# Values of two key heads in one product, 128 columns wide

**Profiler page.** How to read it: one execution, slowest core, us unless ns; L and a number is a source line. 1 busy time by engine, 2 the same in 40 slices (tenths; PEclk the granted TensorE clock), 3 DMA queues, 4 the chain that set the end, 5 groups by cost and what they waited for, 6 DMA issues and landing times. The chain is left out here.

```text
span 1732.5 us, 26909 instructions
## 1 busy us (share of the span) xinstructions
PE 1479.0 (85%) x8683; PEld 986.3 (57%) x8683; DVE 1234.9 (71%) x2834; ACT 796.2 (46%) x1384; POOL 1156.9 (67%) x1023
## 2 busy tenths in 40 slices
PE   4799899999999999999999999989976646544994
PEld 3355556666555655555755657888853313313994
DVE  6976766666776666776677644666469998996774
ACT  2146444335445345544344443535466766532441
POOL 3277677677777577777577754465667565877774
PEclk7599999999999999999999999999978878675997
DMA  6253343323331311312212203024466454533336
GB/s 176 60 109 75 77 96 74 86 59 92 83 86 39 84 37 38 74 44 64 53 38 58 55 13 91 7 65 114 113 171 158 124 140 126 135 113 115 91 94 176
DMA packets 129234, 151.72 MB, mean 88 GB/s; under 512 B 15828, under 2 KB 88928, under 8 KB 128713
## 3 DMA queue, kind: packets, MB, share of 16 engines
q1 hardware_dynamic: 121928, 135.40, 32.4%
q0 software_dynamic: 7168, 14.62, 2.7%
HBM read 65.56 MB, written 34.21 MB: 58 GB/s over the span
## 5 line engine op out<-in xcount | busy, mean ns | idle before, releaser
L879 DVE CUSTOM_DVE_ANT_0 ring<-ring,mask 128x128 f32<-128x128 f32 (+7 forms) x512 | 384.5, 769 | 196.9 <-PE ring L733 131.0
L983 ACT ACTIVATE prob<-ring 128x512 f32<-128x512 f32 x576 | 317.2, 598 | 300.6 <-PE ring L750 299.2
L1033 POOL TENSOR_TENSOR acc<-acc,prob 128x512 f32<-128x512 f32 x263 | 336.4, 1279 | 88.3 <-ACT prob L983 67.2
L766 PE MATMUL ps_o<-prob,v 128*64 128x256 f32 x2304 | 281.6, 386 | 0.8 <-issue 0.7
L749 PE MATMUL ring<-x,k 128*128 128x512 f32 x576 | 263.9, 458 | 5.4 <-ACT prob L983 5.4
L750 PE MATMUL ring<-x,k 128*128 128x512 f32 x576 | 227.1, 394 | 0.0
L766 PEld LDWEIGHTS ps_o<-prob,v 128*64 128x64 f32 x2304 | 154.3, 137 | 97.6 <-issue 30.8
L1030 POOL TENSOR_TENSOR acc<-prob 128x512 f32<-128x512 f32 x139 | 178.0, 1281 | 44.9 <-ACT prob L983 43.4
L3073 POOL TENSOR_TENSOR hc<-st,m_crep 128x1024 f32<-128x1024 f32 x64 | 149.7, 2341 | 77.9 <-DVE st L2759 67.7
L1004 POOL TENSOR_TENSOR other<-other,sin 128x512 f32<-128x512 f32 x96 | 122.3, 1274 | 88.7 <-DVE ring L852 88.6
L749 PEld LDWEIGHTS ring<-x,k 128*128 128x128 f32 x576 | 107.9, 187 | 90.1 <-issue 57.0
(11 more groups left out here) (427 smaller groups left out, 3051.5 us busy)
## 6 DMA issues: line engine op xcount, KB each, us to landing
x<-other SPq DMA_DIRECT2D x256, 128.0 KB, 2.3
x_rep<-u_mem SPq DMA_DIRECT2D x64, 512.0 KB, 4.6
x<-rot SPq DMA_DIRECT2D x128, 128.0 KB, 2.3
sorted_in<-zeros SPq DMA_DIRECT2D x3, 1548.0 KB, 10.4
e_sorted<-sorted_in SPq DMA_DIRECT2D x18, 258.0 KB, 3.2
sorted_out<-e_hid SPq DMA_DIRECT2D x18, 256.0 KB, 2.4
slots_in<-zeros SPq DMA_DIRECT2D x2, 2192.0 KB, 13.6
c_rows<-slots_in SPq DMA_DIRECT2D x16, 274.0 KB, 3.0
```

Of the source, the lines that this page charges most:

```text
L766: mm = e.matmul(ps_o[s * D:(s + 1) * D, qb % 2 * 2 * P:(qb % 2 + 1) * 2 * P], v[g % 2][:, kb, :], prob[i % NPROB][:, s * 2 * P:(s + 1) * 2 ...
L879: e.tensor_tensor_reduce(ps, ps, mask, 1.0, -3.0 * NEG, ALU.add, ALU.min, neg_m[g % 2][:, c, h, qb % QPC:qb % QPC + 1]).then_inc(s1_max.se ...
L983: e.activation(prob[i % NPROB][:, :], banks(("s2",) + key, BANK), ACT.Exp, scale=-1.0).then_inc(s2_exp.sem, 1)
L1033: e.tensor_tensor(total[:, :], total[:, :], tile[:, :], ALU.add).then_inc(summed.sem, 1)
```

**Old kernel.**

| | before |
|---|---|
| median of 3 (lowest, highest), us | 1735.3 (1734.79, 1736.23) |
| the profiled execution's own time, us | 1734.22 |
| its span in the profile, us | 1732.5 |
| TensorE (PE) busy, us | 1479.0 (85%) |
| VectorE (DVE) busy, us | 1234.9 (71%) |
| ScalarE (ACT) busy, us | 796.2 (46%) |
| GpSimd (POOL) busy, us | 1156.9 (67%) |
| mean granted clock of TensorE | 0.923 |

**Computes.**

```python
h = _layernorm(x, axis=-1) * (1 + ca) + sa
x = x + ga * _L0_attn_ref(h, Wq, Wk, Wv, Wo)
# in _L0_attn_ref:
q = (hidden_states @ Wq).reshape(b, s, H, D).transpose(0, 2, 1, 3)
k = (hidden_states @ Wk).reshape(b, s, HKV, D).transpose(0, 2, 1, 3)
v = (hidden_states @ Wv).reshape(b, s, HKV, D).transpose(0, 2, 1, 3)
...
scores = jnp.einsum('bkgqd,bkpd->bkgqp', qg, k) * scale
scores = jnp.where(causal, scores, jnp.float32(-1e+30))
probs = jax.nn.softmax(scores, axis=-1)
out = jnp.einsum('bkgqp,bkpd->bkgqd', probs, v).reshape(b, H, s, D)
...
return out @ Wo
# after it: an expert layer, then modulation, selective scan, expert layer with capacity
```

**Patch.** The values are made in even turns only, for key heads g and g+1 together: each product moves 128 columns of wv, over the same stationary tile of h_t. The work of such a turn is cut into two steps of four token tiles each (V_AT, at 0.45 and 0.65 of the turn, where the single step stood at 0.55); each step fills one bank and is followed by two ScalarE copies, one for each key head. The value buffers are three instead of two. To make room, `scaled` and `mask_f` share a tile, and the two `shift` tiles lie in one, at partitions 0 and 32. The DMAs that zero tables in DRAM, which hung on the "v" step, get a step "zero" of their own at 0.55.

```diff
+V_AT = 0.45, 0.65
+BASE = 32
@@ attention_plan
-        order.append((g + 0.55, ("v", g)))
+        if g % 2 == 0:
+            order += [(g + V_AT[half], ("v", g, half)) for half in range(NCH)]
+        order.append((g + 0.55, ("zero", g)))
@@ attention
+        mask_f = scaled
-        v = [sb(f"v_{i}", [P, NQB, D]) for i in range(2)]
+        v = [sb(f"v_{i}", [P, NQB, D]) for i in range(3)]
-        shift = [sb(f"shift{i}", [G * QPC, P], F32R) for i in range(2)]
-        scaled = sb("scaled", [P, 2, HID])
+        shifts = sb("shift", [2 * BASE, P], F32R)
+        shift = [shifts[i * BASE:i * BASE + G * QPC, :] for i in range(2)]
-                v_pe.add(key), v_copy.add(key)
+                v_pe.add(key), v_copy.add((key, 0)), v_copy.add(key)
@@ tensor
                 elif kind == "v":
-                    g, = key
-                    for n in range(NQB):
-                        t0 = g // HKV * SEQ + n * P
-                        mm = e.matmul(banks(step, BANK)[:, n * D:(n + 1) * D], h_t[:, t0:t0 + P],
-                                      wv[:, g % HKV * D:(g % HKV + 1) * D], start=True, stop=True)
+                    g, half = key
+                    for n in range(QPC):
+                        t0 = g // HKV * SEQ + (half * QPC + n) * P
+                        mm = e.matmul(banks(step, BANK)[:, n * 2 * D:(n + 1) * 2 * D], h_t[:, t0:t0 + P],
+                                      wv[:, g % HKV * D:(g % HKV + 2) * D], start=True, stop=True)
                     mm.then_inc(v_pe.sem, 1)
@@ tensor, "pv"
-                        e.wait_ge(v_copy.sem, v_copy.at[g,])
+                        e.wait_ge(v_copy.sem, v_copy.at[g - g % 2, NCH - 1])
-                        mm = e.matmul(ps_o[...], v[g % 2][:, kb, :],
+                        mm = e.matmul(ps_o[...], v[g % 3][:, kb, :],
@@ scalar
                 elif kind == "v":
-                    g, = key
+                    g, half = key
                     e.wait_ge(v_pe.sem, v_pe.at[key])
-                    if g >= 2:
-                        e.wait_ge(pv_pe.sem, pv_pe.at[(g - 2,) + UNITS[-1]])
-                    e.activation(v[g % 2][:, :, :], banks(step, BANK).rearrange("p (n d) -> p n d", n=NQB), ACT.Copy).then_inc(v_copy.sem, 1)
+                    of = banks(step, BANK).rearrange("p (n i d) -> p n i d", n=QPC, d=D)
+                    for i in range(2):
+                        if g + i >= 3:
+                            e.wait_ge(pv_pe.sem, pv_pe.at[(g + i - 3,) + UNITS[-1]])
+                        e.activation(v[(g + i) % 3][:, half * QPC:(half + 1) * QPC, :], of[:, :, i, :], ACT.Copy).then_inc(v_copy.sem, 1)
@@ sync
-                    e.wait_ge(v_pe.sem, v_pe.at[b * HKV + HKV - 1,])
+                    e.wait_ge(v_pe.sem, v_pe.at[b * HKV + HKV - 2, NCH - 1])
```

More of the change, by code:

```diff
@@ L326, in attention_tensors @@
     cos, sin = sb("cos", [P, SEQ]), sb("sin", [P, SEQ])
-    mask_f = sb("mask_f", [P, 2, P])
-    return wq, wk, wv, wo, cos, sin, mask_f
+    scaled = sb("scaled", [P, 2, HID])
+    return wq, wk, wv, wo, cos, sin, scaled
 EARLY, LATE_LOADS = 7, 1 + HKV * 2
@@ L476, in attention @@
         weights = attention_tensors(nc, ctx, wo)
-        wq, wk, wv, wo, cos, sin, mask_f = weights
+        wq, wk, wv, wo, cos, sin, scaled = weights
+        mask_f = scaled
         mask_1 = sb("mask_1", [P, SEQ], BF16)
@@ L765, in tensor @@
                     for s in range(2):
-                        mm = e.matmul(ps_o[s * D:(s + 1) * D, qb % 2 * 2 * P:(qb % 2 + 1) * 2 * P], v[g % 2][:, kb, :],
+                        mm = e.matmul(ps_o[s * D:(s + 1) * D, qb % 2 * 2 * P:(qb % 2 + 1) * 2 * P], v[g % 3][:, kb, :],
                                       prob[i % NPROB][:, s * 2 * P:(s + 1) * 2 * P], start=kb == 0, stop=kb == qb)
@@ L1079, in sync @@
                                     shift[c][h * QPC:(h + 1) * QPC, :].bitcast(F32)).then_inc(rows_in[g % 2][c].sem, 16)
-                elif kind == "v" and key[0] in (1, 2):
+                elif kind == "zero" and key[0] in (1, 2):
                     k = key[0] - 1
@@ L1084, in sync @@
                                 zeros[:, :, 0:ROW].to_broadcast([P, E1 * CAPACITY // P, ROW])).then_inc(slots_zero, 16)
-                elif kind == "v" and key[0] in (3, 4, 5):
+                elif kind == "zero" and key[0] in (3, 4, 5):
                     e.dma_start(sorted_in[key[0] - 3].rearrange("(s p) n -> p s n", p=P),
                                 zeros[:, :, 0:HID + 1].to_broadcast([P, NBLOCK, HID + 1])).then_inc(slots_zero, 16)
-                elif kind == "v" and key[0] in (6, 7):
+                elif kind == "zero" and key[0] in (6, 7):
                     e.dma_start(by_token[key[0] - 6].rearrange("(s p) n -> p s n", p=P),
```

**Estimate beforehand.** The prediction took TensorE to bound attention. From 1735.3 us it subtracted 13.7 us for fewer value products and added 1.5 us for bank order and short VectorE or GpSimd limits: about 1723 us, range 1717 to 1731.

**Effect.** New time over old: 1.0079, so slower.

The changed kernel takes 1748.97 us (median of 6, 1746.13 to 1756.27) against 1735.05 us before (6 runs, 1730.87 to 1737.35): ratio 1.0079, 95% interval 1.0062 to 1.0096, so 14 us slower. The profiled execution took 1747.84 us, its span 1746.1 us.

The account below looks back on a forecast made before the run.

Parts of the forecast that it names:

- TensorE sets the pace of attention, so what leaves its stream shortens the kernel: In attention, TensorE is busy 187.8 to 193.8 of 200 us; work removed there should shorten the kernel nearly one for one.
- 128 moved columns cost what 64 do, so half the value products save 13.7 us: Value products in attention: 118 ns a record at 64 columns, 122 at 128; halving 256 records removes 13.7 us.
- The two terms of the sum: Value products' cost on TensorE: 29.3 us for 16 narrow bursts before, 15.6 us for 128 wide records after.
- the 1.83 read from one place: Time from a narrow value burst's start to the next product, 1.83 us, so 16 turns cost about 29.3 us.
- the 15.6 from 122 ns a record: Cost of the 128 wide value records left, at the output projection's 122 ns each: 15.6 us.
- Half-size copies on ScalarE and the third buffer do no harm: 32 half-size copies for 16 whole ones, ScalarE under 50% busy; third value buffer keeps waits early enough; no loss counted.
- The new order of the PSUM banks, the two more banks and short stretches where VectorE or GpSimd bind lose 1.5 us together: Attention turns: changed bank order, two more banks in even turns, VectorE or GpSimd perhaps binding in odd ones: 1.5 us lost.
- The strongest way to the other side: Six banks' new order makes TensorE wait, 1.2 us in each of 16 turns, 19 us, ending near 1741; slower: 0.05.
- The stages behind attention only shift: Stages after attention should only move in time; no gain or loss was counted for them.

**Why the prediction was wrong.**

It said 1723 us, between 1717 and 1731, with 0.88 for faster. The kernel became 14 us slower, 1748.97 against 1735.05 us.

- *TensorE sets the pace of attention, so what leaves its stream shortens the kernel:* right. In turns without a new stall the second half of an odd turn, where no values are made, takes 29.8 us instead of 31.6.
- *128 moved columns cost what 64 do, so half the value products save 13.7 us:* right for the products, but the kernel kept less of it. With each wide product split back into two narrow ones and nothing else touched, eleven of fourteen half turns with a value step took 0.78 to 0.86 us more, at 0.84 an estimated 13.4 us for 16 steps. The whole kernel took only 9.5 us more (1758.5 against 1749.0), as the end of the second batch is 4.7 us longer in the profile with wide products (see below). The two terms of the sum were each off: a narrow burst mostly held TensorE 1.73 us, 27.7 us over 16 turns, not the 1.83 read from one place; and a step of 8 wide records held it mostly 1.09 us, 17.4 us for 16, not the 15.6 from 122 ns a record. By these holds alone 10.3 us would be saved. At 0.55 and 0.70, on the banks of the kernel before, a step held TensorE mostly 0.89 or 0.98 us. That 13.7 and 13.4 lie so close is partly luck.
- *Half-size copies on ScalarE and the third buffer do no harm:* nearly right. They are all in the kernel that beat the one before by 0.36%, with the new value steps at 0.55 and 0.70 on the old banks; TensorE waited 2.3 us for value copies in it, where the sum had nothing.
- *The new order of the PSUM banks, the two more banks and short stretches where VectorE or GpSimd bind lose 1.5 us together:* this is the step that failed. With narrow products, where the change brings nothing but its order, banks and copies, the kernel stood 23.5 us above the one before. In its profile the four half turns that stall make 14.5 us of that.
- *The strongest way to the other side was TensorE waiting on unread banks, 1.2 us in each of 16 turns:* that was the mechanism, in another shape; the chance of a slower kernel was put at 0.05. Its 1741 us is not far from the 1749 measured, but that is luck: the waits were not spread over 16 turns. It came as stalls in four turns (3, 4, 9 and 10), where TensorE idled 4.2 to 4.6 us of a half turn instead of 0.7. In two of them (4 and 9) the clock also fell: after a 1.98 us stall at 640 us its mean grant was 0.72 and 0.56 over the next five microseconds, and 16 product records took 2.94 instead of 1.95 us.
- *The stages behind attention only shift:* from the last exponential of attention to the end took 677.8 us instead of 675.1 in the profiled runs, and 676.4 to 680.4 in the other kernels, none of which touches them. Of the 13.6 us between the spans, 9.0 arose between the first and the last exponential, 1.9 before and 2.7 behind. The 2.7 us can't be put down to the change.

The main cause of the measured loss is the banks: four half turns in which TensorE waits for a bank that is not yet read are 14.5 us longer in sum, and the kernel is 13.9 us slower. The kernel hands out six PSUM banks by nominal times, greedily; two value steps at 0.45 and 0.65 of every second turn, for one at 0.55 of every turn, change who gets which bank for all that follows. Wide first scores need two neighbouring banks, and where the two rotations in flight leave no two separate pairs (banks 5 and 1, or 5 and 3, instead of 4 and 5) a score is given the pair that VectorE has yet to read. Two pairs of kernels show it with nothing but bank numbers changed. The kernel before with other banks went from 1734.9 to 1748.1 us. The new value products at 0.55 and 0.70 went from 1751.7 us, on the banks that the kernel hands out, to 1731.3 us on the banks of before. The changed kernel itself, with its steps at 0.45 and 0.65, was not run on other banks that fit it. With the wide products' steps at 0.35 and 0.55, on banks handed out as ever, the loss was gone too: 1734.3 us.

This account had a narrower form first: only a score on the banks of the score just before it costs, some 4 us each. It fell twice. A rule against that case moved the score to a bank with an unread rotation and made the kernel 11 us slower (1760.2 us). And steps at 0.55 and 0.70, with more than twice as many such cases, cost 3 us more and not 30. What held is that the assignment must be judged as a whole, by when each bank has been read.

What the lowered clock adds is seen in turns with the same banks. Turns 3 and 9 both idle 4.6 us in the second half, and turns 4 and 10 both 4.2. Turn 9, where the clock fell, took 35.7 us and turn 3, at a granted clock of 1.00, 34.1; turn 4, where it fell, 36.3 and turn 10, at 1.00, 34.7. That is 1.6 us in each of the two.

The page "TensorE: Matmul & The Clock Gate" of the Trainium skill, in the section "A second HAM failure mode: psum-queue depth-cycling", tells of a kernel whose short idle times between groups of products, as it cycles through PSUM banks, make the clock go back and forth between its two levels; that kernel is in bf16 with 512 moved columns. This trace agrees in turns 4 and 9, where the clock fell right after idle times of 1.96 and 1.98 us (at 640 us the products behind took 2.94 for 1.95 us), and not in turns 3 and 10, where it stayed at 1.00.

Open: at the end of the second batch TensorE idled 3.8 us for VectorE, where it was 1.8 us, as VectorE's work there waits, by way of GpSimd, for the reload of x. That landed 7.0 us after its issue (584.7 to 591.7) instead of 5.1 (583.5 to 588.6). Between 592 and 599 us the granted clock was 0.51, and the half turn there (exponentials 288 to 306) took 47.0 us instead of 42.6. In the profiles of all five kernels with wide products the reload took 6.4 to 7.4 us and that half turn 45.6 to 47.8, in the three with narrow ones 4.7 to 5.1 and 42.2 to 42.6; nothing was run to tell why. How much of the loss lies in the place of the value steps, apart from banks, wasn't separated: at 0.55 and 0.70 on the banks of before the kernel stands 3.8 us below the one before (1735.11 beside those runs), where the width alone gives 9.5 with the late reload already counted in it, so that the places, the copies and the third buffer together cost some 5.7 us there.

**What to carry to other kernels.**

When buffers are handed out by a greedy pass over a planned order, a step added, dropped or moved changes the buffer of every later step. Price the new assignment, not only the new step: list for each step which buffer it gets and when its last reader is done, before and after. To find out whether a change or its side effect on the assignment costs, run the new work on the old assignment, and the old work on another one. Where one user needs two neighbours, place the long holders so that separate pairs stay free: of six banks, holders in 4 and 5 or in 2 and 5 left two pairs, holders in 1 and 5 or in 3 and 5 left pairs that overlap, and the scores stalled.

**What the runs showed of the hardware.**

A record that moves 128 float32 columns over a 128x128 stationary tile took 281 ns, one that moves 64 took 271, and the output projection's 275. In bursts the narrow ones follow each other every 108 ns (1.73 us for 16). A step of 8 wide ones held TensorE mostly 1.09 us, 136 ns each, and from turn 2 on between 0.81 and 1.41 us by its place; with the steps at 0.55 and 0.70 on the banks of the kernel before it was mostly 0.89 or 0.98 us, 111 or 122 ns each.

The same stall of 2 us (1.96 to 1.98 us of idle time before a wide first score) was followed by the lower clock in turns 4 and 9 of the changed kernel, and not in turns 3 and 10. In turn 4 the granted clock was 0.50 from 308.8 to 312.2 us; over turns 3 and 10 it was 1.00. Where it fell the half turn took 1.6 us more (36.3 against 34.7, 35.7 against 34.1).
